# A fused decoder layer: one PSUM bank per selector sum changed, the first weight matrix's sums placed behind the fourth folding, more scaling on ScalarE, one weight load issued earlier

## The chip, the cores and the metric

One core of a Trainium2 chip runs the whole program. The metric is device time in microseconds (us) from start to end of one execution; less is better. TensorE is called PE, VectorE DVE, ScalarE ACT, GpSimd POOL, and SyncE, which issues most of the transfers, SP.

## What is computed

One decoder layer on `x` of shape (4, 512, 512), in float32, in three residual steps:

```
x = x + L0_attn(layernorm(x))            # a linear recurrence with decay (32 heads, 8 key and 16 value channels)
x = x + L0_xattn(layernorm(x), ctx_512)  # attention over 64 context rows, 16 heads, latent weights
x = x + L0_ffn(layernorm(x))             # gate, up, down with ternary weights and 8-bit activations

# recurrence: per head, over time t
ot = r @ (S + bonus * k v^T);   S = S * exp(-exp(w)) + k v^T
# r, w, k, v, g come from x + delta * mus, mus from a low-rank product; group norm, times g * sigmoid(g), @ Wo
# each weight matrix of the ffn
scale = 1 / clip(mean(|w|), 1e-5);   wq = clip(round(w * scale), -1, 1) / scale
```

## The kernel before

The 512 time steps of each of the four sequences are two chunks of 256, so there are eight chunks, numbered 0 to 7. The *front* of a chunk is the first residual step (transpose, low-rank product, the five paths w, k, v, r, g, eight scans, the norm, `wo`), the *back* is the other two. A `turn(scan, back, ahead, coming)` is written out for each engine: in one turn the scans of chunk `scan`, the back of the chunk before it, and the projections of the chunk after it (`ahead`) are interleaved by hand, and `coming` is loaded. Each engine works through its own list in order; semaphores alone tie them together. Nine turns run, the third to the sixth of them from a loop (`Fori`) in which semaphore targets are computed in registers.

The first two turns have no back. They do the setup instead:

- **Folding.** The attention weights come in eight pairs of heads, 0 to 7. `fold(pair)` multiplies them: PE works (L523 to L567), ACT empties the banks of the values (L1024 to L1039), DVE those of the scores (L1435), SP ships the results to scratch tensors (`ship`, L388 and L391) and loads pair + 2 (L385). Pairs 0 to 3 lie in the first turn (`fold_now`), 4 to 7 in the second (`quantize_now`).
- **Quantising** the three ffn matrices, 128 x 8192 values each (0 gate, 1 up, 2 down). ACT sums absolute values in eight parts of 1024 columns (`magnitudes`, L1056); one small matmul adds over the partitions (`weight_total`, L581), and DVE makes the scale of it (`total`, L1460 to L1464). Then each value is scaled and rounded by adding a magic number (`scaled_raw`: on DVE L1477, on ACT L1063), clamped to one step either side (`clamped`, DVE L1481) and written as bf16 (`settle`, DVE L1488). DVE's semaphore `wq_done` counts the settled pieces.

The raw values of matrix 0, and later those of matrix 2, lie in one area, which the cross attention, the ffn and two of the replicated value tiles use afterwards; matrix 1's head lies where the score results wait to be shipped (`gv`), its tail where the value results did (`wf`).

Eight PSUM banks are shared; `psum_jobs` lists in what order each is used, and a job waits until the job before it in its bank has been read. In the front, `g` is the gate (two halves, read by `f_gate`: ACT's tanh L1143, DVE L1587), `red` are the selector sums that add the scans' products over the keys (`f_reduce`, PE L682), `rkb` is the bonus term (PE L663, read by ACT L1135), `xT` the transposed next chunk (PE L595). DVE does eight units a chunk: `f_states` (four scans, L1616) and `f_outputs` (L1632). Each unit needs a value tile that SP replicates by four transfers (L418) and POOL multiplies with the keys (L2014). `blend` (DVE L1571) and `add_x` (POOL L2005, DVE L1554 for k) mix a path's input.

## Time and profile before

| | |
|---|---|
| median of 3 runs | 1162.28 us (1160.05 to 1162.68) |
| time of the profiled execution | 1160.59 us |
| its span | 1158.8 us, so 1.8 us lie around it |
| PE | busy 1046.3 us, 90% |
| DVE | busy 885.1 us, 76% |
| ACT | busy 573.0 us, 49% |
| POOL | busy 316.4 us, 27% |
| mean granted TensorE clock | 0.963 of full speed |

The span is cut at the places of the setup: up to about 113 us runs the first turn, to about 230 us the second, and from there the turns that repeat. A row of a timeline gives the start, the busy time, the engine, the line, the operation and how many, and in brackets how long the engine sat idle ahead of it and what it waited for. Times are in us.

### The profile page before, as it was taken

How to read it: one execution, taken by the hardware profiler on the slowest of the kernel's cores; microseconds unless marked ns; L12 is line 12 of the kernel's file. 1: busy time of each engine (PE TensorE's matmuls, PEld its weight loads, DVE VectorE, ACT ScalarE, POOL GpSimd, SP SyncE). 2: the span in 40 equal slices, each digit the busy share in tenths (PEclk: the TensorE clock that was granted, in tenths of full speed). 3: DMA queues.
4: the chain of work that ended last, by engine and by line, in shares of the span. 5: the costliest groups of instructions: out<-in, count | busy, mean ns of one | idle time of the engine just before them, and what ended most of it. 6: DMA issues, size and time to landing. Idle time of an engine off the chain costs nothing.

```text
span 1158.8 us, 15401 instructions
## 1 busy us (share of the span) xinstructions
PE 1046.3 (90%) x5048; PEld 628.8 (54%) x5078; DVE 885.1 (76%) x1503; ACT 573.0 (49%) x1262; POOL 316.4 (27%) x212
## 2 busy tenths in 40 slices
PE   6968988499999999899999999999999999889785
PEld 4546546344674467545763467447744676345444
DVE  3338957997798788787898779877897878756674
ACT  3352457345554456354645464455544564466444
POOL 0015322442215312352045213522154124401000
PEclk9879998799999999999999999999999999989898
DMA  9975977442016300532035202620162006212000
GB/s 338 412 256 156 283 267 294 99 119 74 20 35 166 109 19 20 130 92 91 12 81 145 91 1 55 182 73 19 26 175 104 6 19 149 100 43 73 1 19 19
DMA packets 64147, 126.64 MB, mean 109 GB/s; under 512 B 6336, under 2 KB 39360, under 8 KB 60096
## 3 DMA queue, kind: packets, MB, share of 16 engines
q1 hardware_dynamic: 62048, 110.92, 31.3%
q10 hardware_dynamic: 2016, 14.68, 3.7%
q8 instruction: 44, 0.72, 0.3%
q14 instruction: 39, 0.32, 0.1%
HBM read 71.05 MB, written 20.97 MB: 79 GB/s over the span
## 4 chain that ended last, share of the span: by engine, by line
PE 55%; DVE 22%; issue 9%; ACT 6%; DMA 5%; POOL 2%; SPq 1%; DVEq 0%; ACTq 0%; POOLq 0%
PE bank L499 32%; PE bank L761 4%; DVE work L1616 4%; PE bank L807 3%; PE bank L622 3%; DVE work L1744 3%; DMA work<-in_ffn 2%; PE bank L682 2%; PE bank L513 2%; DVE work L1743 2%; POOL work L2028 1%; DVE st L1753 1%; DVE work L1727 1%; PE bank L798 1%; DVE work L1544 1%
## 5 line engine op out<-in xcount | busy, mean ns | idle before, releaser
L499 PE MATMUL bank<-work,wp 128*128 128x256 f32 (+2 forms) x960 | 225.9, 390 | 4.6 <-DVE work L1544 2.6
L499 PEld LDWEIGHTS bank<-work,wp 128*128 128x128 f32 (+2 forms) x960 | 174.2, 185 | 48.8 <-issue 16.4
L499 PE MATMUL bank<-wf,work 128*128 128x512 bf16 x738 | 169.6, 382 | 14.3 <-issue 7.1
L2005 POOL TENSOR_TENSOR work<-work 128x512 f32<-128x512 f32 x64 | 70.5, 1122 | 388.0 <-DVE work L1571 388.0
L2014 POOL TENSOR_TENSOR work<-work 128x1024 f32<-128x1024 f32 x60 | 144.5, 2412 | 109.4 <-DMA work<-work 109.4
L1616 DVE TENSOR_TENSOR_SCAN work<-bank,work 128x256 f32<-128x256 f32 x240 | 160.6, 733 | 8.1 <-POOL work L2014 1.8
L499 PEld LDWEIGHTS bank<-wf,work 128*128 128x128 bf16 x768 | 72.6, 98 | 106.1 <-issue 9.6
L761 PE MATMUL bank<-gv,work 128*128 128x512 f32 x256 | 119.2, 604 | 2.6 <-ACT work L1189 2.1
L499 PE MATMUL bank<-gv,work 128*128 128x512 f32 x256 | 117.3, 602 | 0.2
L1177 ACT ACTIVATE work<-bank,st 128x64 f32<-128x64 f32 x256 | 76.2, 323 | 70.2 <-DVE st L1677 69.9
L1744 DVE TENSOR_TENSOR work<-work 128x1024 f32<-128x1024 f32 (+1 forms) x80 | 82.1, 1026 | 0.0
L1743 DVE TENSOR_TENSOR work<-work 128x1024 f32<-128x1024 f32 (+1 forms) x80 | 80.6, 1008 | 1.7
L1632 DVE TENSOR_TENSOR work<-work,bank 128x1024 f32<-128x1024 f32 x64 | 78.0, 1219 | 1.7
L807 PE MATMUL bank<-wp,work 128*128 128x128 f32 x512 | 71.6, 290 | 6.8 <-ACT work L1222 6.8
L499 PEld LDWEIGHTS bank<-gv,work 128*128 128x128 f32 x256 | 46.8, 191 | 55.6 <-issue 55.3
L761 PEld LDWEIGHTS bank<-gv,work 128*128 128x128 f32 x256 | 45.6, 190 | 56.0 <-issue 52.1
L807 PEld LDWEIGHTS bank<-wp,work 128*128 128x128 f32 x512 | 65.3, 200 | 11.1 <-ACT work L1222 8.1
L622 PE MATMUL bank<-zx,wp 32*128 32x256 f32 x320 | 66.6, 398 | 2.4 <-DVE work L1571 1.5
L1571 DVE TENSOR_TENSOR work<-bank,work 128x512 f32<-128x512 f32 x80 | 51.0, 684 | 23.0 <-PE bank L499 15.6
L499 PE MATMUL bank<-wp,work 128*128 128x512 f32 x128 | 60.1, 623 | 8.0 <-POOL work L2028 8.0
L1753 DVE TENSOR_REDUCE st<-work 128x1 f32<-128x512 f32 x64 | 42.2, 683 | 31.2 <-ACT work L1228 31.2
L1213 ACT ACTIVATE work<-bank,st 128x512 f32<-128x512 f32 x64 | 43.1, 685 | 44.0 <-PE bank L499 37.6
(162 smaller groups left out, 1548.9 us busy)
## 6 DMA issues: line engine op xcount, KB each, us to landing
work<-work SPq DMA_DIRECT2D x240, 128.0 KB, 2.5
gv<-g_scratch SPq DMA_DIRECT2D x16, 1024.0 KB, 5.7
gv<-v_scratch ACTq DMA_DIRECT2D x14, 1024.0 KB, 5.0
wf<-in_pairs SPq DMA_DIRECT2D x7, 1792.0 KB, 8.6
v_scratch<-wf SPq DMA_DIRECT2D x64, 128.0 KB, 6.6
g_scratch<-gv SPq DMA_DIRECT2D x8, 1024.0 KB, 8.6
xin<-in_x SPq DMA_DIRECT2D x8, 512.0 KB, 3.5
work<-in_ffn SPq DMA_DIRECT2D x1, 4096.0 KB, 27.0
```

The lines of the kernel that those rows point to most:

```text
L499: last = mm(dst, l, r, start=(n == 0), stop=(n == len(pairs_) - 1), **kw)
L622: last = mm(job.bank[:, C * a:C * a + C], wx2[r:r + RLO, k // 4, (2 * j + a) * P:(2 * j + a) * P + P], zx[r:r + RLO, k, :], start=True, st ...
L761: last = mm(job.bank[:], cross(n).aT[i][:, h, :], gv[:, h // 4, h % 4, :], start=(h == 0), stop=(h == 7))
L807: last = mm(ps[:, a * P:a * P + P], hT[:, j % 2, a * P:a * P + P], had, start=True, stop=True)
L1177: last = f(cross(n).et[i][:, XL * head:XL * head + XL], job.bank[:, XL * h:XL * h + XL], ACT.Exp, bias=mx[:, q, h:h + 1], accum_out=sm[:, ...
L1616: last = v.tensor_tensor_scan(S[:, vv, 1:C + 1], decay.bank[:, C * m:C * m + C], vrep(n, u)[:, vv, :], S[:, vv, 0:1], ALU.mult, ALU.add)
L1632: v.tensor_tensor(S[:, :, 0:C], S[:, :, 0:C], r.bank[:, C * m:C * m + C].unsqueeze(1).to_broadcast([P, 4, C]), ALU.mult).then_inc(s["rs_re ...
L1743: v.tensor_tensor(dst[:, g, 0, :], src[:, g, 0, :], src[:, g, 1, :], ALU.add)
L1744: v.tensor_tensor(dst[:, g, 1, :], src[:, g, 0, :], src[:, g, 1, :], ALU.subtract).then_inc(s["bfly"], 1)
L1753: v.tensor_reduce(ypart[:, j:j + 1], yy[:, 512 * j:512 * j + 512], AX.X, ALU.max, apply_absolute_value=True).then_inc(scaled(n, 0)[0], 1)
L2005: g.tensor_tensor(a, a, xT[:, 2 * j:2 * j + 2, 1:C + 1], ALU.add).then_inc(s["mixed"], 1)
L2014: g.tensor_tensor(kv, kv, kT[:, m, :].unsqueeze(1).to_broadcast([P, 4, C]), ALU.mult).then_inc(s["kv_ready"], 1)
```

## The change

It has five parts.

1. In `psum_jobs` the selector sums 0 move from bank 0 to bank 3, the bank of the first half of the gate; `rkb` moves from 3 to 0, `red` 1 from 3 to 0, and the two `xT` swap banks 0 and 2.
2. First turn: ACT sums matrix 0 behind the evictions of `fold(3)`, three parts ahead of the decay and five behind it; PE's `weight_total(0)` stands behind both halves of v. ACT scales all of matrix 0 in two pieces, DVE no longer does.
3. Second turn: ACT scales the last quarter of matrix 1 and, as before, all of matrix 2; the norm statistics of the back (`deviation`, `normalised`, `scale_shift`) move behind the sums. On DVE the blends of w and k stand ahead of the statistics, `f_sums(n, 1)` ahead of `fold(6)`, `total(2)` ahead of the blend of g, and the four pieces of matrix 2 are spread among the two units.
4. SP: matrix 1's tail is loaded ahead of shipping the last scores, and the first part of matrix 2 behind the head of matrix 1.
5. At the start the cosine and sine tables have a transfer of their own, and the context and the first weights stand ahead of the other constants.

```diff
-    front = [(0, "xT", 0), (2, "xT", 1), (0, "z"), ...
+    front = [(2, "xT", 0), (0, "xT", 1), (0, "z"), ...
-             (1, "decay"), (3, "rkb"), (0, "red", 0), (3, "red", 1), (1, "var"), ...
+             (1, "decay"), (3, "red", 0), (0, "rkb"), (0, "red", 1), (1, "var"), ...
@@ SP, start and ship
-            sp.dma_start(wp[:, 0:consts], pack[:, 0:consts]).then_inc(s["const_in"], 16)
             sp.dma_start(cin[:, 0, :], ctx_t).then_inc(s["ctx_in"], 16)
             sp.dma_start(cin[:, 1, :], ctx_roll).then_inc(s["ctx_in"], 16)
+            sp.dma_start(wp[:, 0:trig], pack[:, 0:trig]).then_inc(s["trig_in"], 16)
             sp.dma_start(ring[0][:, 0:PAIR_VALUES], pairs[0, :, 0:PAIR_VALUES]).then_inc(s["first_in"], 16)
+            sp.dma_start(wp[:, trig:consts], pack[:, trig:consts]).then_inc(s["const_in"], 16)
...
+                if pair == NPAIR - 1:
+                    for w in range(2):
+                        sp.wait_ge(s[f"v_out{w}"], 128 * (NPAIR // 2))
+                    load_raw(1, 4096, 8192, "raw1_tail_in")
                 sp.wait_ge(*pair_read(pair, "g11"))
@@ PE, first turn
-                    weight_total(0)
                     pe.wait_ge(s["pack2_in"], 16)
...
                     project(p, "v", ("v", 1), wv, 1, 2)
+                if fold_now:
+                    weight_total(0)
@@ ACT, turn
-                if quantize_now:
-                    magnitudes(2, range(0, 2))
...
                     magnitudes(1, range(0, 4))
-                    deviation(n, sk, "b", 2, 0)
                 if fold_now:
                     fold(2)
-                    magnitudes(0, range(0, 6))
                 if ahead:
                     f_tanh_w(p)
...
                 if quantize_now:
-                    normalised(n, sk, "b", 2, 0, xs[:, scan[1], :, :], cross(n).xn)
+                    scaled_raw(1, RAW[1][3:4])
+                    magnitudes(2, range(0, 2))
                 if ahead:
                     f_projected(p, "k", kT)
                 if fold_now:
                     fold(3)
-                    magnitudes(0, range(6, 8))
+                    magnitudes(0, range(0, 3))
                 if ahead:
                     f_decay(p)
+                if fold_now:
+                    magnitudes(0, range(3, 8))
...
+                if fold_now:
+                    scaled_raw(0, CLAMPED)
+                if quantize_now:
+                    deviation(n, sk, "b", 2, 0)
+                    scaled_raw(2, RAW[2][0:2])
+                    normalised(n, sk, "b", 2, 0, xs[:, scan[1], :, :], cross(n).xn)
+                    scaled_raw(2, RAW[2][2:4])
@@ DVE
+            def quantize(m, j):
+                lo, hi = RAW[m][j]
+                if (m, j) in SCALED:
+                    ve.wait_ge(s["raw_scaled"], SCALED[m, j])
+                else:
+                    scaled_raw(m, lo, hi)
+                clamped(m, lo, hi)
+                settle(m, lo, hi)
...
+            def clamp_first(j):
+                ve.wait_ge(s["raw_scaled"], j + 1)
+                clamped(0, *CLAMPED[j])
...
                 if fold_now:
                     total(0)
-                    scaled_raw(0, 0, 8192)
...
+CLAMPED = [(0, 4096), (4096, 8192)]
+SCALED = {(1, 3): 3, (2, 0): 4, (2, 1): 5, (2, 2): 6, (2, 3): 7}
```

How the lists stand now, at three places. First ACT in the first turn, where `wf<-bank` are the evictions of a folding, `work,st<-work 128x1024` the absolute sums, and L1107 (now L1109) and L1116 (L1118) the tanh of w and the eviction of k. Before:

```order
25 L1024 ACTIVATE wf<-bank 128x512 x2
26 L1056 ACTIVATE work,st<-work 128x1024 x6
27 L1107 ACTIVATE wt<-bank 64x256
28 L1116 ACTIVATE work<-bank 128x512
29 L1028 ACTIVATE work<-bank 128x256
30 L1031 ACTIVATE wf<-bank 128x512
...
34 L1024 ACTIVATE wf<-bank 128x512 x2
35 L1056 ACTIVATE work,st<-work 128x1024 x2
36 L1122 ACTIVATE work<-bank,wp 128x256
37 L1123 ACTIVATE work<-bank,wp 128x256
38 L1116 ACTIVATE work<-bank 128x512 x2
39 L1130 ACTIVATE bank<-work 128x512
40 L1143 ACTIVATE work<-bank 128x512 x2
```

and now:

```order
25 L1026 ACTIVATE wf<-bank 128x512 x2
26 L1109 ACTIVATE wt<-bank 64x256
27 L1118 ACTIVATE work<-bank 128x512
28 L1030 ACTIVATE work<-bank 128x256
...
33 L1026 ACTIVATE wf<-bank 128x512 x2
34 L1058 ACTIVATE work,st<-work 128x1024 x3
35 L1124 ACTIVATE work<-bank,wp 128x256
36 L1125 ACTIVATE work<-bank,wp 128x256
37 L1058 ACTIVATE work,st<-work 128x1024 x5
38 L1118 ACTIVATE work<-bank 128x512 x2
39 L1132 ACTIVATE bank<-work 128x512
40 L1065 ACTIVATE work<-work,wp,st 128x4096 x2
41 L1145 ACTIVATE work<-bank 128x512 x2
```

No absolute sum stands ahead of the evictions of `fold(3)` any more, and two scalings of 4096 columns stand ahead of the gate's tanh. Next DVE at the end of the second turn, from the last quarter of matrix 1 on (`wf<-wf`); L1612 and L1616 are a unit's states, L1632 its outputs, L1587 the gate. Before:

```order
124 L1477 TENSOR_SCALAR wf<-wf,st 128x2048
125 L1481 TENSOR_SCALAR wf<-wf 128x2048
126 L1488 TENSOR_SCALAR wf<-wf 128x2048
127 L1460 TENSOR_REDUCE st<-bank 128x1
...
130 L1481 TENSOR_SCALAR work<-work 128x2176
131 L1488 TENSOR_SCALAR wf<-work 128x2176
132 L1481 TENSOR_SCALAR work<-work 128x2048
133 L1488 TENSOR_SCALAR wf<-work 128x2048
134 L1612 TENSOR_REDUCE work<-carry 128x4
...
138 L1587 SCALAR_TENSOR_TENSOR work<-work,bank 128x512
```

and now:

```order
124 L1486 TENSOR_SCALAR wf<-wf 128x2048
125 L1493 TENSOR_SCALAR wf<-wf 128x2048
126 L1534 RECIPROCAL st<-st 128x2
127 L1536 SCALAR_TENSOR_TENSOR st<-st 128x2
128 L1486 TENSOR_SCALAR work<-work 128x2176
129 L1493 TENSOR_SCALAR wf<-work 128x2176
130 L1619 TENSOR_REDUCE work<-carry 128x4
...
134 L1486 TENSOR_SCALAR work<-work 128x2048
135 L1493 TENSOR_SCALAR wf<-work 128x2048
136 L1594 SCALAR_TENSOR_TENSOR work<-work,bank 128x512
```

The scaling of the last quarter is gone, the total of matrix 2 stands further ahead, and one piece of matrix 2 stands inside the first unit. Last SP in the second turn (`in_ffn` are the raw weights, `v_scratch` and `g_scratch` the shipping of the last pair). Before:

```order
46 L378 DMA work<-in_ffn 128x3072
47 L388 DMA v_scratch<-wf 64x512 x8
48 L391 DMA g_scratch<-gv 128x4x512
49 L378 DMA wf<-in_ffn 128x4096
50 L378 DMA gv<-in_ffn 128x4096
51 L378 DMA work<-in_ffn 128x5120
```

and now:

```order
47 L389 DMA v_scratch<-wf 64x512 x8
48 L379 DMA wf<-in_ffn 128x4096
49 L396 DMA g_scratch<-gv 128x4x512
50 L379 DMA gv<-in_ffn 128x4096
51 L379 DMA work<-in_ffn 128x3072
52 L379 DMA work<-in_ffn 128x5120
```

The tail of matrix 1 passed the last scores, and the first part of matrix 2 fell behind the head of matrix 1. In PE's list the loop body also has 20 more rows of register arithmetic, since the banks' use counts changed; ACT's list has the like.

## Rows read from the trace of the kernel before

**Rows 1.** PE's waits, whole span: line, releaser, us in total, times, longest.

```profile
PE bank L682 <- DVE work L1587: 16.9, 2, 13.6
PE bank L513 <- ACT wf L1031: 9.2, 1, 9.2
```

**Rows 2.** Windows: length, busy PE, PEld, DVE, ACT, POOL, granted clock, DMA share, GB/s.

```profile
72.00:76.00 4.00, 3.43 (x4) 1.17 (x4) 0.00 (x0) 1.27 (x4) 0.00 (x0) 0.50 0.02 6
220.00:224.00 4.00, 0.00 (x0) 0.00 (x0) 3.90 (x7) 2.20 (x2) 0.00 (x0) 0.50 0.36 81
500.00:800.00 300.00, 287.92 (x1394) 168.56 (x1402) 245.82 (x430) 150.73 (x347) 94.49 (x65) 0.99 0.26 76
```

**Rows 3.** Timeline of PE, first turn, fold(1) and then from fold(3) on.

```profile
27.18 1.94 PE L513 MATMUL bank<-wf 128*128 128x512 f32 x4
33.90 3.84 PE L499 MATMUL bank<-work,wp 128*128 128x256 f32 x16
...
72.57 3.78 PE L513 MATMUL bank<-wf 128*128 128x512 f32 x4 [9.22 <-ACT wf L1031]
82.29 1.13 PE L653 MATMUL bank<-wt,wp 128*128 128x256 f32 x4
85.52 7.15 PE L499 MATMUL bank<-work,wp 128*128 128x256 f32 x32
95.47 12.29 PE L499 MATMUL bank<-work,wp 128*128 128x256 f32 x48 [0.88 <-DVE work L1571]
110.98 0.64 PE L682 MATMUL bank<-work,wp 128*32 128x256 f32 x8 [3.23 <-DVE work L1587]
```

**Rows 4.** Timeline of ACT, first turn.

```profile
63.97 1.06 ACT L1056 ACTIVATE work<-work 128x1024 bf16<-128x1024 f32 x1 [10.02 <-DMA work<-in_ffn]
65.15 1.06 ACT L1056 ACTIVATE work<-work 128x1024 bf16<-128x1024 f32 x1
92.71 0.60 ACT L1116 ACTIVATE work<-bank 128x512 f32<-128x512 f32 x1 [2.86 <-PE bank L499]
```

**Rows 5.** Timelines of SP, POOL and DVE, end of the first turn.

```profile
93.33 2.60 SPq L418 DMA_DIRECT2D xs<-work  x4
97.89 3.73 POOL L2014 TENSOR_TENSOR xs<-xs,work 128x1024 f32<-128x1024 f32 x1 [1.12 <-DMA xs<-work]
101.65 2.68 DVE L1616 TENSOR_TENSOR_SCAN work<-bank,work,xs 128x256 f32<-128x256 f32 x4 [2.12 <-POOL xs L2014]
110.26 0.66 DVE L1587 SCALAR_TENSOR_TENSOR work<-work,bank 128x512 f32<-128x512 f32 x1
```

**Rows 6.** Timeline of PE, second turn: the variance ahead of fold(7).

```profile
150.21 1.79 PE L694 MATMUL bank<-work,wp 128*64 128x256 f32 x8 [2.05 <-ACT work L1148]
```

**Rows 7.** Timelines of SP, then ACT: the last shipping and matrix 1's loads.

```profile
167.05 0.38 SPq L391 DMA_DIRECT2D g_scratch<-gv  x1
167.55 0.43 SPq L378 DMA_DIRECT2D wf<-in_ffn  x1
172.29 0.35 SPq L378 DMA_DIRECT2D gv<-in_ffn  x1
...
177.50 1.06 ACT L1056 ACTIVATE work<-wf 128x1024 bf16<-128x1024 f32 x1 [7.42 <-DMA wf<-in_ffn]
182.38 1.06 ACT L1056 ACTIVATE work<-gv 128x1024 bf16<-128x1024 f32 x1 [0.19 <-DMA gv<-in_ffn]
```

**Rows 8.** Timelines, end of the second turn: DVE, then ACT and POOL.

```profile
205.59 1.74 DVE L1477 TENSOR_SCALAR wf<-wf,st 128x2048 f32<-128x2048 f32 x1
215.38 2.05 DVE L1481 TENSOR_SCALAR work<-work 128x2176 f32<-128x2176 f32 x1 [2.27 <-ACT work L1063]
...
213.15 4.19 ACT L1063 ACTIVATE work<-work,wp,st 128x2176 f32<-128x2176 f32 x2 [9.87 <-DVE st L1464]
208.24 3.33 POOL L2014 TENSOR_TENSOR work<-work 128x1024 f32<-128x1024 f32 x1
```

**Rows 9.** Instructions of line 1488 on `wf<-wf`: ns min/median/max, first and last start.

```profile
L1488 DVE TENSOR_SCALAR wf<-wf x2: 1227/2240/3254, 201.4 to 209.4; 128x2048 bf16<-128x2048 f32 x2
```

More of the change, by code:

```diff
@@ L1062, in scaled_raw @@
                     a = raw_cols(m, lo, hi)
-                    f(a, a, ACT.Identity, bias=magic, scale=wrs[:, m:m + 1]).then_inc(s["raw2_scaled"], 1)
+                    f(a, a, ACT.Identity, bias=magic, scale=wrs[:, m:m + 1]).then_inc(s["raw_scaled"], 1)
             def deviation(n, t, side, per, k):
@@ L1868, in turn @@
                     f_scan(n, b, h, range(7, 8))
+                if scan:
+                    f_sums(n, 1)
                 if quantize_now:
                     fold(6)
-                if scan:
-                    f_sums(n, 1)
                 if ahead:
@@ L1899, in turn @@
                     f_out(n, b, h)
+                    if quantize_now:
+                        blend(p, "w")
+                        blend(p, "k")
+                        add_x(p, "k")
                     for i in range(CT):
@@ L1908, in turn @@
                     fold(1)
-                if ahead:
+                if ahead and not quantize_now:
                     blend(p, "w")
@@ L1958, in turn @@
                 if quantize_now:
-                    quantize(1, 6144, 8192)
-                    total(2)
-                    last_quantized(0)
-                    last_quantized(1)
+                    quantize(1, 3)
+                    scale_shift(n, sk, "b", 2, 0)
+                    quantize(2, 0)
                 elif coming:
@@ L2078 @@
 SCORES = [(0, 0), (1, 0), (0, 1), (1, 1)]
-LAST_RAW = [(0, 2176), (4096, 6144), (2176, 4096), (6144, 8192)]
-SETTLED = {piece: j + 1 for j, piece in enumerate([(0, 0), (0, 3072), (0, 7168), (1, 0), (1, 2048), (1, 4096), (1, 6144)]
-                                                  + [(2, lo) for lo, _ in LAST_RAW])}
-ASUMS = [8, 18, 24]
+RAW = [[(0, 3072), (3072, 7168), (7168, 8192)],
+       [(0, 2048), (2048, 4096), (4096, 6144), (6144, 8192)],
+       [(0, 2176), (4096, 6144), (2176, 4096), (6144, 8192)]]
+CLAMPED = [(0, 4096), (4096, 8192)]
+SETTLED = {piece: j + 1 for j, piece in enumerate([(m, lo) for m in range(3) for lo, _ in RAW[m]])}
+SCALED = {(1, 3): 3, (2, 0): 4, (2, 1): 5, (2, 2): 6, (2, 3): 7}
+ASUMS = [8, 16, 24]
 SMALL = {"qs": 4, "ysc0": 15, "ysc1": 24}
```

65 lines of the change are left out of this document (27 added, 38 removed).

## The prediction

> **What bounds the kernel now.** I read the table of busy times first: PE is busy for 90% of the span, so the 10% in which it is idle are what a re-ordering can win. The view of waits says where they are. Two waits stand out [rows 1]: PE waits once for 9.2 us in a folding (L513) for an eviction by ACT, and twice, 16.9 us together, at the selector sums (L682) for DVE's reading of the gate; the longer of the two is 13.6 us. Both lie in the two turns of the setup. In the turns that repeat there is nothing of that size: from 500 to 800 us PE is busy for 287.9 of 300 us at a clock of 0.99 [rows 2]. So what the setup saves is carried to the end as a shift, since nothing in the repeating turns starts by a clock of its own, and what the change does to the repeating turns can only be small.
>
> Then the timelines of the two places. At 63.35 us (72.57 less 9.22) PE stands in `fold(3)`, whose tiles ACT has not evicted [rows 3]. ACT is not busy: it has sat idle for 10.02 us on the raw values of matrix 0, which land at 63.97, with `fold(3)`'s evictions behind six sums in its list. It then needs 1.18 us for each part (65.15 less 63.97) [rows 4]. When PE goes on, it goes at half clock, 0.50 [rows 2]. The second place is the end of the second turn, where DVE quantises while PE has nothing to do: 3.90 of 4 us busy against 0.00 from 220 to 224 [rows 2]. There a microsecond off DVE is a microsecond off the program.
>
> **Part 1, the first turn.** ACT now evicts `fold(3)` before it touches matrix 0. The same stretch of `fold(1)`, from the first values to the end, took 6.7 us at full clock (33.90 less 27.18), so `fold(3)` ends at 63.35 + 6.7 = 70.1 instead of 82.3 [rows 3]. From there to the end of the blend's wait took PE 82.29 to 94.6 = 12.3 us before, and nothing in it is new: it ends at 82.4. Gain so far 12.2 us.
>
> What could be late instead? ACT: last eviction of `fold(3)` at about 68.7, three sums (3.5), the decay (0.9), five sums (5.9): 79. The first half of v is then evicted at about 79.6, the second when PE has it, at 80.7, 12 us before the old 92.71 [rows 4]. The raw values are in at 64, five microseconds before they are asked for. `weight_total(0)` comes at 80.2, with its sums done at 79. Scaling costs ACT 4.19 us for 4224 columns [rows 8], so 8.1 us for 8192, about 81.4 to 89.6; PE fills the gate's first half near 91 (80.1 plus what it took before from the end of v), so ACT is free just in time. DVE loses the scaling of 8192 columns. Its first clamp can start at 85.5 and must be over before the first scan. That scan hangs on v's eviction by way of SP and POOL, 101.65 less 93.31 = 8.3 us [rows 4, 5], so it comes at 89.0. The clamp of 4096 columns needs between 2.5 us (twice a settling of 2048 [rows 9]) and 3.9 (by 2.05 us for 2176 columns [rows 8]), so it fits with 1 us to spare or costs 0.4. From the first scan to the reading of the gate's second half, 110.26 less 101.65 = 8.6 us: 97.7 instead of 110.26, 12.6 us earlier.
>
> Here the bank of the selector sums 0 matters. PE waited 3.23 us at 110.98 for this reading [rows 3]. Now the sums need only the gate's first half and are done ahead of it, and `rkb`, in bank 0, waits for the second half. That takes 0.6 us of sums out of the path. Part 1 together: 12.6 + 0.4 to 0.6, **13.0 us**. The bounds are 9.2 (the stall alone is won, the rest meets another wait) and 15.
>
> In the repeating turns the bank does nothing: there PE's own list ends with 16 matmuls of `k_down`, and the whole kernel has only 16.9 - 13.6 - 3.2 = 0.1 us of this wait outside the setup [rows 1, 3]. Its cost there is register arithmetic, 20 rows in PE's loop body passed twice, 40 in all; at 0 to 50 ns each not hidden it is 0 to 2 us. I take 0.5. The swapped `xT` half waits for `f_sums(n, 1)`; two matmuls of the attention and four transposes lie over it.
>
> **Part 2, the second turn.** With `f_sums(n, 1)` ahead of `fold(6)`, the variance no longer waits 2.05 us for ACT's square [rows 6]; the transposes end earlier and `f_sums` itself needs the last selector sums, so 0.6 us stay: **1.4 us** (0 to 2.05).
>
> The transfers: the last scores are shipped at 167.05, the tail of matrix 1 starts at 167.55, the head at 172.29, when the shipping has landed, and they are there at 177.5 and 182.3 [rows 7]. Two transfers of 2 MB come 4.9 us apart, and they land in the order of their issue: the queue is full. Issued ahead of the scores, the tail lands earlier, but the head, which must wait for the shipping, keeps its place or gets 1 us. ACT sums the tail first and then needs the head. So **0.5 us** (-2 to 2). The Trainium skill (DMA: Bandwidth & Descriptors, Two DMAs through the same engine are not ordered) says that the descriptors within one queue of one DMA engine start in order; the landings 4.9 us apart agree. By that rule the shipping comes 2 us later behind the tail's 2 MB, which is the lower bound of this term.
>
> The first part of matrix 2 comes behind the head: 1.5 MB, 3.7 us at that pace, at about 186. ACT asks for it at about 190, so it is covered with 4 us.
>
> On DVE, from the scale of matrix 1 to the last piece: the scaling of matrix 1's last quarter, 1.74 us, goes to ACT, and the wait of 2.27 us for ACT's first scaling of matrix 2 goes, since the total stands some 8 us further ahead [rows 8]; that ACT starts only after the square root's table and the deviation still leaves it a lead of about 1 us. **4.0 us** (0 if ACT is late there again, 8 with what follows). Then there is a slow instruction: the same settling took 1.23 us at 201.4 and 3.25 at 209.4 [rows 9], while POOL had its product from 208.24 to 211.57 [rows 8]. If no DVE instruction meets a product any more, 2 us, or 4 with a second such case, come on top; I take none. The Trainium skill (SBUF — State Buffer, Who interferes with whom) says that VectorE and GpSimd share a port pair as an exclusive lock, and that the loser is blocked for the whole instruction; the row agrees, 2.0 us late beside a product. By that rule the 2 us move to another piece, since the products stay where they are, and the sum stays as it is; without it the sum would be 2 to 4 us better.
>
> **The clock.** PE's wait is now shorter at the gate (13.6 less some 4), but it is split: short waits ahead of the selector sums, `rkb` and `fold(4)`. In the wait at 220 to 224 the granted clock was 0.50, the 1.2 GHz level [rows 2]; the 3.23 us at 110.98 had cost nothing visible, since the sums that followed took 0.64 us as elsewhere [rows 3]. Should `fold(4)` run at that level for its first stretch, it costs up to 9.7 - 6.7 = 3.0 us by the two foldings. I take 1.
>
> **The start.** 256 KB and 64 KB instead of 457 KB and 256 KB stand ahead of the first weights, so PE may begin up to 1 us earlier, but it then waits for the second part of them, which has the same bytes ahead of it. Nothing.
>
> **The sum** is 13.0 + 1.4 + 0.5 + 4.0 - 0.5 - 1 = 17.4 us off the profiled execution's 1160.59: 1143.2. That execution lies 1.7 us below the median of the runs shown and inside their spread, so I say **1143**.
>
> **Rivals.** (a) *The second turn gives nothing*: ACT has the scalings, the deviation, a norm and two table loads in one line ahead of the gate's tanh, and if DVE waits there as it did, or the port takes its toll, only part 1 and the 1.4 are left: 1160.6 - 13.0 - 1.4 + 1.5 = about 1148. For it speaks ACT's lead of only 1 us; against, that ACT was idle for 9.87 us at this place [rows 8]. 0.20. (b) *The first turn's stall moves*: v's eviction, behind eight sums, makes the first scan late. Only 9.2 us or less are won there, 1152. Against it stands ACT's count above. 0.08. (c) *The port's 4 us vanish and the clock stays up*: 1160.6 - 17.4 - 4 - 1 = about 1138. 0.15. (d) *Slower*: the first two sums of matrix 2 stand ahead of ACT's evictions of k and the decay; if their transfer, now last in the queue, is late, PE's second half of v, the gate and everything behind wait for it one for one. It is expected at 186 against 190; it would have to come at about 212 to make the program slower than before, 26 us late, which is more than the 10 us that any 2 MB took [rows 7]. 0.02. (e) *No change*, since the stall is hidden by a wait on DVE that I read wrongly: 0.02. My own case has 0.53, with a range of its own from 1140 to 1147.
>
> **The numbers.** The range runs from 1135 to 1151: it takes in (a), most of (c) and leaves out (b), (d), (e). Within 0.2%, 2.3 us, is what a measurement of this kernel can't tell from no change. Faster has 0.96, within 0.2% 0.02, slower 0.02.
>
> **What would show it.** PE's wait at L513 for ACT is gone, and `fold(3)` takes about 6.7 us at full clock. The first selector sums start near 95 and `fold(4)` near 100. The head of matrix 1 lands some 15 us earlier than before. PE's wait at the gate in the second turn falls from 13.6 to 5 to 9 us, and the first scan of the third turn starts 17 to 20 us earlier. From then on the two traces run in parallel. I am wrong if a new wait of more than 3 us shows in the first turn on ACT's v or on the clamp, if DVE waits for ACT's scaling, or if the repeating turns come out longer by more than 1 us each.

## The result and the profile after

The changed kernel takes 1150.24 us (median of 4 runs, 1145.57 to 1152.06), against 1161.87 for the kernel before on the same chip (4 runs, 1160.05 to 1162.68): a ratio of 0.9896, with a 95% interval from 0.9864 to 0.9928. It is faster by 11.6 us. Forecast were 1143 us and a gain of 17.4 on the profiled execution. The profiled execution after took 1150.76 us with a span of 1148.9, so 9.8 us less than the one before. Lines moved by one to eleven: L513 is now L514, L663 is L664, L682 is L683, L1481 is L1486, L1488 is L1493, L1587 is L1594, L1616 is L1623, L1632 is L1639, L2014 is L2025.

First the waits that answer to [rows 1]. PE's waits of the whole span, the same columns:

```profile
PE bank L683 <- DVE work L1639: 11.7, 8, 5.3
PE bank L582 <- ACT work L1058: 7.4, 1, 7.4
PE bank L683 <- DVE work L1594: 5.3, 2, 3.9
PE bank L664 <- DVE work L1594: 3.7, 2, 2.8
```

The 9.2 us for ACT's evictions are gone, and the waits for DVE's reading of the gate fell from 16.9 to 9.0 us: 5.3 at the selector sums, and 3.7 that moved to `rkb` (L664), as the change of banks had it. But the longest wait for DVE's `f_outputs` (L1639) is now 5.3 us instead of 1.4, and PE waits 7.4 us for the sums of matrix 1 where it waited 2.3.

The first turn, which answers to [rows 3]. Timeline of PE:

```profile
48.49 3.56 PE L514 MATMUL bank<-wf 128*128 128x512 f32 x4
64.84 1.94 PE L514 MATMUL bank<-wf 128*128 128x512 f32 x4
71.56 1.13 PE L654 MATMUL bank<-wt,wp 128*128 128x256 f32 x4
96.64 0.64 PE L683 MATMUL bank<-work,wp 128*32 128x256 f32 x8 [1.41 <-DVE work L1594]
100.11 2.05 PE L664 MATMUL bank<-work,wp 128*128 128x256 f32 x4 [2.83 <-DVE work L1594]
103.10 1.22 PE L524 MATMUL bank<-work,wf 128*128 128x256 f32 x2
```

The row at 64.84 stands where the row with the wait of 9.22 us stood; from it to the end of `fold(3)` it is 71.56 less 64.84 = 6.7 us, at full clock (granted 1.00), as forecast. The same place was reached at 82.29 before, 10.7 us later. `fold(4)` begins at 103.10 instead of 113.18, 10.1 us earlier. Most of what is missing from 13 us stands in two rows at the lower clock: at 48.49 four matmuls of `fold(2)` took 3.56 us (granted 0.54) where the other rows of this form took 1.94, and at 100.11 `rkb` took 2.05 (granted 0.50 from 100 to 104), against 1.13 at L663 before.

ACT's and DVE's part of it, timelines of ACT and then DVE:

```profile
80.13 0.58 ACT L1118 ACTIVATE work<-bank 128x512 f32<-128x512 f32 x1
81.75 0.60 ACT L1118 ACTIVATE work<-bank 128x512 f32<-128x512 f32 x1 [1.05 <-PE bank L500]
82.98 7.48 ACT L1065 ACTIVATE work<-work,wp,st 128x4096 f32<-128x4096 f32 x2
...
86.80 2.29 DVE L1486 TENSOR_SCALAR work<-work 128x4096 f32<-128x4096 f32 x1 [0.45 <-ACT work L1065]
91.35 2.68 DVE L1623 TENSOR_TENSOR_SCAN work<-bank,work,xs 128x256 f32<-128x256 f32 x4 [2.13 <-POOL xs L2025]
```

V's halves are evicted at 80.13 and 81.75 (forecast 79.6 and 80.7), the scaling takes 7.48 us (8.1), and the first clamp takes 2.29 (2.5 to 3.9) and hides under the wait for POOL. The first scan is at 91.35, 10.3 us before the old 101.65 [rows 5], where 89.0 was forecast.

The end of the second turn is where it went otherwise. Timelines of DVE and then POOL, which answer to [rows 8]:

```profile
203.85 2.68 DVE L1623 TENSOR_TENSOR_SCAN work<-bank,work 128x256 f32<-128x256 f32 x4
215.89 1.15 DVE L1486 TENSOR_SCALAR work<-work 128x1920 f32<-128x1920 f32 x1
217.08 3.19 DVE L1493 TENSOR_SCALAR wf<-work 128x1920 bf16<-128x1920 f32 x1
220.19 3.37 DVE L1486 TENSOR_SCALAR work<-work 128x2048 f32<-128x2048 f32 x1
223.59 3.25 DVE L1493 TENSOR_SCALAR wf<-work 128x2048 bf16<-128x2048 f32 x1
227.01 2.68 DVE L1623 TENSOR_TENSOR_SCAN work<-bank,work 128x256 f32<-128x256 f32 x4
...
216.43 9.33 POOL L2025 TENSOR_TENSOR work<-work 128x1024 f32<-128x1024 f32 x3 [8.90 <-DMA work<-work]
```

And the same two engines in the kernel before:

```profile
221.33 2.67 DVE L1616 TENSOR_TENSOR_SCAN work<-bank,work 128x256 f32<-128x256 f32 x4
230.97 3.25 DVE L1481 TENSOR_SCALAR work<-work 128x1920 f32<-128x1920 f32 x1
...
237.98 2.68 DVE L1616 TENSOR_TENSOR_SCAN work<-bank,work 128x256 f32<-128x256 f32 x4
...
225.57 2.34 POOL L2014 TENSOR_TENSOR work<-work 128x1024 f32<-128x1024 f32 x1 [9.29 <-DMA work<-work]
230.85 2.34 POOL L2014 TENSOR_TENSOR work<-work 128x1024 f32<-128x1024 f32 x1 [0.33 <-DMA work<-work]
```

The first scan of the first unit comes 17.5 us earlier (221.33 to 203.85), just as the sum wanted. Then 6.5 us are lost: the third turn's first scan comes only 11.0 us earlier (237.98 to 227.01). The last two pieces of matrix 2 took 7 us before, from 230.97 to 237.98, one of the four instructions slow. Now they take 11.1 us, from 215.89 to 227.01, three of the four slow: 4.1 us. The other 2.4 are no loss, since the second piece now stands inside the first unit and no longer ahead of it. The slow ones lie beside POOL's three products. Before, the products ran beside the scans and only the last met a piece.

### The profile page after: what moved, and what is told of

Read it like the earlier page. It is cut to its first block, busy times and chain, and to the rows that moved or that the text cites. A ratio compares the mean times of both kernels' runs of the same rounds, so it can differ in the third digit from the quotient of the medians.

```text
span 1148.9 us, 15510 instructions
## 1 busy us (share of the span) xinstructions
PE 1051.1 (91%) x5078; PEld 630.3 (55%) x5078; DVE 881.3 (77%) x1501; ACT 583.2 (51%) x1265; POOL 319.1 (28%) x212
## 4 chain that ended last, share of the span: by engine, by line
PE 58%; DVE 21%; issue 9%; ACT 5%; DMA 3%; POOL 2%; SPq 1%; DVEq 0%; ACTq 0%; POOLq 0%
PE bank L500 34%; PE bank L762 4%; DVE work L1623 4%; PE bank L623 4%; PE bank L808 4%; DVE work L1751 3%; PE bank L683 2%; PE bank L514 2%; DVE work L1750 2%; POOL work L2039 1%; DVE st L1760 1%; DVE work L1734 1%; PE bank L799 1%; DVE work L1551 1%; DVE work L1639 1%
## 5 line engine op out<-in xcount | busy, mean ns | idle before, releaser
L500 PE MATMUL bank<-wf,work 128*128 128x512 bf16 x768 | 176.1, 382 | 10.8 <-issue 4.9
L2025 POOL TENSOR_TENSOR work<-work 128x1024 f32<-128x1024 f32 x60 | 146.4, 2445 | 109.6 <-DMA work<-work 109.6
L1623 DVE TENSOR_TENSOR_SCAN work<-bank,work 128x256 f32<-128x256 f32 x240 | 160.6, 733 | 7.4 <-POOL work L2025 1.1
L762 PE MATMUL bank<-gv,work 128*128 128x512 f32 x256 | 119.2, 604 | 2.1 <-ACT work L1191 2.1
L500 PE MATMUL bank<-gv,work 128*128 128x512 f32 x256 | 120.9, 617 | 0.1
L1639 DVE TENSOR_TENSOR work<-work,bank 128x1024 f32<-128x1024 f32 x64 | 78.0, 1219 | 1.7
L808 PEld LDWEIGHTS bank<-wp,work 128*128 128x128 f32 x512 | 65.1, 199 | 11.1 <-ACT work L1224 8.1
```

Source lines behind the costliest of these rows:

```text
L500: last = mm(dst, l, r, start=(n == 0), stop=(n == len(pairs_) - 1), **kw)
L762: last = mm(job.bank[:], cross(n).aT[i][:, h, :], gv[:, h // 4, h % 4, :], start=(h == 0), stop=(h == 7))
L808: last = mm(ps[:, a * P:a * P + P], hT[:, j % 2, a * P:a * P + P], had, start=True, stop=True)
L1623: last = v.tensor_tensor_scan(S[:, vv, 1:C + 1], decay.bank[:, C * m:C * m + C], vrep(n, u)[:, vv, :], S[:, vv, 0:1], ALU.mult, ALU.add)
L1639: v.tensor_tensor(S[:, :, 0:C], S[:, :, 0:C], r.bank[:, C * m:C * m + C].unsqueeze(1).to_broadcast([P, 4, C]), ALU.mult).then_inc(s["rs_re ...
L2025: g.tensor_tensor(kv, kv, kT[:, m, :].unsqueeze(1).to_broadcast([P, 4, C]), ALU.mult).then_inc(s["kv_ready"], 1)
```

## Experiments

Each was timed in five rounds against the kernel before on its own chip; ratios are to that kernel, and are not quite the ratios of the medians. The four kernels under the next heading share a chip. So do the two under "The first turn alone" with the banks alone and the old place of `f_sums`, and so do the remaining four.

### The changed kernel again, and the place of the second piece

The changed kernel unaltered:

> The changed kernel once more, unaltered, so that the next three have it on the same chip. Every theory expects 0.990 of the time before, about 1150 us. The end of the second turn should read as in its first profile: the last two pieces of matrix 2 take about 11 us on DVE (215.9 to 226.8) where four instructions of 1.2 us each would take 4.8, and POOL's three products lie beside them in one stretch of 9.3 us.

Measured: 1148.82 us, ratio 0.9916 (0.9894 to 0.9937). The two measurements together put the gain at about 11 us. The profiled execution has a span of 1144.1, 4.8 less than the first. Timelines of PE, DVE and POOL:

```profile
47.54 1.94 PE L514 MATMUL bank<-wf 128*128 128x512 f32 x4
99.88 1.22 PE L524 MATMUL bank<-work,wf 128*128 128x256 f32 x2
...
212.44 3.19 DVE L1493 TENSOR_SCALAR wf<-work 128x1920 bf16<-128x1920 f32 x1
215.55 3.38 DVE L1486 TENSOR_SCALAR work<-work 128x2048 f32<-128x2048 f32 x1
...
211.74 9.39 POOL L2025 TENSOR_TENSOR work<-work 128x1024 f32<-128x1024 f32 x3 [10.33 <-DMA work<-work]
```

With the same program `fold(2)` now ran at 1.94 us and `fold(4)` began at 99.88, 3.2 us earlier than in the first profile and 13.3 earlier than before. But 13.3 us is not what the short first turn is always worth: in the 11 profiles of kernels that have it whole, `fold(4)` began between 98.33 and 104.29, at 102.0 in the mean, 11.2 us before the old 113.18, and two of those in which `fold(2)` ran at full clock had it only at 101.86 and 102.10. The slow pieces are there again, to a hundredth of a microsecond: they are no accident.

Then the second piece of matrix 2 back ahead of both units:

```diff
                     quantize(2, 0)
+                    quantize(2, 1)
...
-                if quantize_now:
-                    quantize(2, 1)
                 if ahead:
                     f_gate(p, 0)
```

> The changed kernel, with the second piece of matrix 2 settled directly behind the first, ahead of both units, where the kernel before had it. Theory A (what was lost at the end of the second turn was lost to POOL's products, which run beside the last two pieces): the products wait for this second piece, so they come about 7 us earlier, beside the units' scans, and most of the last two pieces' instructions fall back to 1.2 us; the first scan of the third turn comes 4 to 6 us earlier than in the changed kernel, and the time is about 1145. Theory B (the last pieces are slow in themselves, or their wait for ACT is what is slow): they stay at 3.2 us each and the time stays at 1150. Theory C (PE becomes the bound at this place, so DVE's time there is hidden): pieces at 1.2 us, but the time stays within 2 us of 1150.

Measured: 1146.56 us, 0.9878 (0.9852 to 0.9903). Timelines of DVE and POOL:

```profile
203.69 3.40 DVE L1486 TENSOR_SCALAR work<-work 128x2048 f32<-128x2048 f32 x1
218.16 3.29 DVE L1486 TENSOR_SCALAR work<-work 128x1920 f32<-128x1920 f32 x1
...
222.57 1.22 DVE L1486 TENSOR_SCALAR work<-work 128x2048 f32<-128x2048 f32 x1
...
203.59 2.41 POOL L2024 TENSOR_TENSOR work<-work 128x1024 f32<-128x1024 f32 x1 [2.36 <-DMA work<-work]
218.09 2.35 POOL L2024 TENSOR_TENSOR work<-work 128x1024 f32<-128x1024 f32 x1 [0.39 <-DMA work<-work]
```

Theory A's mechanism, but less of it than expected. The products ran beside the scans again, and of the last two pieces' four instructions one is slow instead of three. But the moved piece met another product (203.59), so from the first scaled piece to the third turn's first scan 24.05 us remain of 25.94 (201.17 to 225.22, against 201.07 to 227.01): 1.9 us, not 4 to 6. The ratio is the better one, but its interval meets that of the unaltered kernel.

Products made late, the wait alone changed:

```diff
-                            sp.wait_ge(s["wq_done"], SETTLED[2, 4096])
+                            sp.wait_ge(s["wq_done"], len(SETTLED))
```

> The changed kernel, with SP's transfer for the third unit of the scans (and so POOL's three products behind it) waiting for all pieces of matrix 2 instead of the second one. Theory A: no product lies beside the last pieces, so each of their four instructions takes 1.2 us instead of 3.2 to 3.4, and DVE is done with them about 6 us earlier; but the first scan of the third turn then waits for its product, some 8 us behind the last piece, so it starts at about 229 instead of 227 and the time is 1150 to 1152. Theory B (the pieces are slow in themselves): they stay at 3.2 us, the product comes 8 us behind them, and the time is about 1158.

Measured: 1149.93 us, 0.9923 (0.9902 to 0.9945), close to theory A's 1150 to 1152 and far from theory B's 1158. Timeline of DVE:

```profile
211.67 1.15 DVE L1486 TENSOR_SCALAR work<-work 128x1920 f32<-128x1920 f32 x1
...
215.18 1.23 DVE L1493 TENSOR_SCALAR wf<-work 128x2048 bf16<-128x2048 f32 x1
223.21 2.67 DVE L1623 TENSOR_TENSOR_SCAN work<-bank,work 128x256 f32<-128x256 f32 x4 [6.73 <-POOL work L2025]
```

This is the sharpest of the runs: not one instruction on DVE differs, only when POOL runs, and the last two pieces are fast (the two instructions left out took 1.16 and 1.22 us). Theory B, that they are slow in themselves, is out. The 6.4 us gained (4.7 us for the two pieces, 211.67 to 216.4, instead of 11.1) are spent on the wait of 6.73 us for the product, so this run shows what slows the pieces, and not what the program would gain without it.

All pieces ahead of both units:

```diff
                     quantize(2, 0)
+                    quantize(2, 1)
+                    quantize(2, 2)
+                    quantize(2, 3)
```

(and no other place has them).

> The changed kernel, with all four pieces of matrix 2 settled ahead of both units. Theory A: the first product can start only some 5 us behind the second piece, when all pieces are done, so none meets one; all eight instructions take 1.2 to 1.3 us, and the first scan of the third turn comes at about 221 instead of 227: 1144. PE's wait for the gate's first half grows by what the pieces take there (about 7 us), but DVE's line as a whole is shorter by 6. Theory C (PE bounds this place): the wait of PE moves ahead of the selector sums and is not given back, 1150 or above. Against theory A would be new slow instructions elsewhere, at the gate or the outputs beside a product.

Measured: 1147.69 us, 0.9909 (0.9883 to 0.9936). The profile is the best of all, a span of 1140.2, and the third turn's first scan comes 4.7 us before that of the unaltered kernel on this chip (217.71 against 222.39). One piece met a product. PE's wait for the gate grew to 12.09 us and the one for L1639 left the place. Then DVE waits 1.44 us for PE, and at PE's first eight matmuls of the form `128*64 128x256` in the third turn (252.73 against 255.07) 2.3 of the 4.7 us are left: with DVE's list shorter, PE bounds the place in part, as theory C had it. The times don't confirm it: their interval holds the changed kernel's.

### The first turn alone

```diff
@@ PE
-                    weight_total(0)
                     pe.wait_ge(s["pack2_in"], 16)
...
+                if fold_now:
+                    weight_total(0)
@@ ACT
                     fold(2)
-                    magnitudes(0, range(0, 6))
...
                     fold(3)
-                    magnitudes(0, range(6, 8))
+                    magnitudes(0, range(0, 3))
                 if ahead:
                     f_decay(p)
+                if fold_now:
+                    magnitudes(0, range(3, 8))
```

> The kernel before, with one part of the change: in the first turn ACT sums matrix 0 behind the evictions of the fourth folding and PE adds the sums behind both halves of v. DVE still scales matrix 0, and all else is as before. By the first step of the forecast PE's wait of 9.2 us is gone and the folding runs at full clock. What is left of it at the fifth folding depends on DVE: its scaling of 8192 columns (four times 1.74 us, 7 us) now comes only when the later sums are in, close ahead of the first scan. If that scaling is in the way, the fifth folding starts about 10 us earlier and the time is about 1150; if DVE has the room, 12.5 us and 1148. Rival, that the stall only moves to v's eviction: under 9 us, 1152 or more.

Measured: 1152.2 us, 0.9921 (0.9899 to 0.9944). By the ratio this is 9.2 us off the 1162.53 of its chip; by the trace `fold(4)` begins at 106.49, 6.7 us earlier than before, where about 10 or more were expected. The row of PE that tells it:

```profile
86.21 13.05 PE L499 MATMUL bank<-work,wp 128*128 128x256 f32 x48 [4.66 <-DVE work L1573]
```

DVE's scaling of matrix 0 stands ahead of the blend of r (L1573), and PE waits 4.66 us for that blend instead of 0.88, and then runs a part of the projections at the low clock (granted 0.50 from 86.2 to 90; 13.05 us for 48 matmuls, 10.60 in the changed kernel). DVE is in the way, ahead of the first scan already.

With ACT scaling matrix 0 as well:

```diff
+                if fold_now:
+                    scaled_raw(0, CLAMPED)
@@ DVE
-                    scaled_raw(0, 0, 8192)
...
-                    clamped(0, 0, 4096)
+                    clamp_first(0)
```

> The run before, and ACT scales matrix 0 too: together the first turn's part of the change, with the second turn, the transfers, the banks and the start as before. Theory A (what the change won, it won in the first turn, and the second turn gave back what it gained): fifth folding 12 us earlier, time about 1148, and so within 2 us of the changed kernel's. Theory B (the second turn does contribute): the time is 3 us or more above the changed kernel's, 1152 or more.

Measured: 1147.7 us, 0.9896 (0.9871 to 0.9922). That is the changed kernel's ratio to the fourth digit, with nothing of the second turn, the transfers, the banks or the start. By the ratios ACT's scaling is worth 2.9 us of the 12.1 (0.9921 less 0.9896, of 1162.53), with intervals that overlap; the traces say it more clearly: `fold(4)` begins at 102.26 here and at 106.49 in the run before, though `fold(2)` ran at the low clock only here (3.54 us against 1.94). Theory A: the rest of the change, together, is worth nothing that these times can tell, and the third turn's first scan is at 226.62 here, at 227.01 in the first profile of the changed kernel.

### The other parts, one by one

The banks alone, on the kernel before:

```diff
-    front = [(0, "xT", 0), (2, "xT", 1), (0, "z"), ...
+    front = [(2, "xT", 0), (0, "xT", 1), (0, "z"), ...
-             (1, "decay"), (3, "rkb"), (0, "red", 0), (3, "red", 1), ...
+             (1, "decay"), (3, "red", 0), (0, "rkb"), (0, "red", 1), ...
```

> The kernel before with the change of PSUM banks alone. In the first turn the selector sums 0 no longer wait for the gate's second half, which takes their 0.6 us out of the path (-0.6); the repeating turns have 40 more rows of register arithmetic on PE (0 to +2 us). Expected 1159 to 1161. If in the two setup turns the sums' earlier start also splits PE's wait so that the clock stays up, 1158; if the clock falls in a place where it did not before, 1162.

Measured: 1159.28 us, 0.9983 (0.9966 to 1.0), at the near edge of the expectation. And the old banks in the changed kernel, the same edit reversed:

> The changed kernel with the old PSUM banks. In the profiles so far the stretch from the third turn's first scan to the end took 919.6, 917.2 and 920.8 us with the old banks, and 921.7 to 923.4 with the new ones; two turns within the loop differ by 0.13 us each (122.35 against 122.22), and the rest lies where the loop's body starts anew, where a turn takes 3.1 to 4.8 us more with the old banks and 4.6 to 6.6 us more with the new. Theory A (the banks cost 2 to 3 us in the repeating turns, and give less than 1 in the setup): 1147, and the turn with the loop's return takes 125 to 127 us. Theory B (the banks are neutral and the differences are each execution's own): 1149 to 1150, with a return of 127 to 129. Theory C (the banks give 0.6 us as forecast, and cost nothing): 1150.

Measured: 1145.51 us, 0.9854 (0.983 to 0.9877), the lowest median and ratio of all kernels run, from 4 runs. A turn with the loop's return, by the rows of one same matmul a turn apart. Timelines of PE, the changed kernel and then the one with the old banks:

```profile
407.27 1.94 PE L500 MATMUL bank<-work,wp 128*64 128x256 f32 x8
535.75 1.94 PE L500 MATMUL bank<-work,wp 128*64 128x256 f32 x8
```

```profile
407.03 1.94 PE L500 MATMUL bank<-work,wp 128*64 128x256 f32 x8
533.46 1.94 PE L500 MATMUL bank<-work,wp 128*64 128x256 f32 x8
```

That is 128.48 against 126.43 us. In all profiles the turn took 124.9 to 127.0 us with the old banks (six: 125.3, 127.0, 125.4, 126.4, 124.9, 126.6, mean 125.9) and 125.3 to 129.0 with the new (eight: 128.5, 128.3, 127.3, 129.0, 126.9, 127.4, 126.9, 125.3, mean 127.5). One window shows where such a difference lies. The changed kernel's first profile, the same columns as in [rows 2]:

```profile
460.00:468.00 8.00, 7.08 (x37) 5.75 (x38) 6.14 (x11) 2.54 (x3) 5.32 (x2) 0.79 0.24 53
```

and with the old banks:

```profile
460.00:468.00 8.00, 7.34 (x45) 5.29 (x47) 7.55 (x12) 2.54 (x3) 5.00 (x2) 1.00 0.35 79
```

PE waits some 2 us twice at this place whichever the banks; behind the first wait the clock fell in the one profile (0.79) and not in the other (1.00). So theory A's figures came out, but its mechanism is not shown. The execution that was profiled is the slowest of the four (1150.58), and from the third turn's first scan to the end it took 921.8 us (227.02 to 1148.8), against 921.9 in the changed kernel (227.01 to 1148.9): most of what the turn with the return saved, a later one took (124.0 us against 122.5). And the two experiments on the banks don't agree: by the one the new banks gain 0.2% on the kernel before, by the other they lose about 0.5% on the changed one. What the banks are worth stays open, between a gain of 2 us and a loss of 5 to 7.

The old place of the last sums of the scans:

```diff
-                if scan:
-                    f_sums(n, 1)
                 if quantize_now:
                     fold(6)
+                if scan:
+                    f_sums(n, 1)
```

> The changed kernel with DVE's last sums of the scans (second half) back behind the seventh folding. The forecast gave this move 1.4 us (0 to 2.05), so 1150.5 against 1149; the waits of PE should show the variance late by about 2 us again. If what followed it was bound by the transfers of matrix 1, the seventh folding is late but the first quantising is not, and the time does not change.

Measured: 1149.0 us, 0.989 (0.9867 to 0.9912). The trace has the delay: the third turn's first scan is at 230.04 against 227.01 in the first profile of the changed kernel, whose first scan of all is at the same place (91.54 and 91.35). That is 2.8 us, twice the forecast. But one trace doesn't carry it: from the start of `fold(4)` to DVE's first scaling of matrix 1 this run took 76.7 us, and the run with the second piece early, which has `f_sums` ahead, took 76.3. The stretch from `fold(4)` to the variance says more: 36.5 us in the mean of the nine profiles with `f_sums` ahead (35.1 to 37.7), 37.7 in that of the five with it behind (37.0 to 38.2), so 1.2 us. PE's wait for the variance did not come back: it waits 0.96 us at the transposes ahead of it instead, 0.29 in the changed kernel. The times neither confirm nor refute any of this.

The old place of the tail's load:

```diff
@@ SP, ship
-                if pair == NPAIR - 1:
-                    ...
-                    load_raw(1, 4096, 8192, "raw1_tail_in")
@@ SP, turn
                     ship(7)
+                    ...
+                    load_raw(1, 4096, 8192, "raw1_tail_in")
```

> The changed kernel with the load of matrix 1's tail back behind the shipping of the last scores. The forecast gave this move 0.5 us (-2 to 2). In the profile of the changed kernel the shipping took 8.5 us from its issue behind the tail instead of 5.2, so the head was issued later after it, and it landed 10.9 us earlier than before, as much as the shipping moved. Theory A: with the tail back the shipping lands 3 us earlier, the head is issued 3 us earlier but behind the tail, and lands at the same time within 1 us; the time stays at 1149 to 1150. Theory B: the head lands 2 us later or more, ACT's sums end later, 1151 or more.

Measured: 1148.18 us, 0.9887 (0.9865 to 0.9908). Timelines of SP and ACT in the changed kernel, which answer to [rows 7], then in this run:

```profile
153.12 0.36 SPq L379 DMA_DIRECT2D wf<-in_ffn  x1
155.70 0.38 SPq L396 DMA_DIRECT2D g_scratch<-gv  x1
164.17 0.35 SPq L379 DMA_DIRECT2D gv<-in_ffn  x1
...
161.58 1.06 ACT L1058 ACTIVATE work<-wf 128x1024 bf16<-128x1024 f32 x1 [4.55 <-DMA wf<-in_ffn]
171.53 1.06 ACT L1058 ACTIVATE work<-gv 128x1024 bf16<-128x1024 f32 x1 [5.25 <-DMA gv<-in_ffn]
```

```profile
155.54 0.38 SPq L392 DMA_DIRECT2D g_scratch<-gv  x1
160.60 0.35 SPq L379 DMA_DIRECT2D gv<-in_ffn  x1
...
166.18 1.06 ACT L1057 ACTIVATE work<-wf 128x1024 bf16<-128x1024 f32 x1 [9.30 <-DMA wf<-in_ffn]
171.05 1.06 ACT L1057 ACTIVATE work<-gv 128x1024 bf16<-128x1024 f32 x1 [0.18 <-DMA gv<-in_ffn]
```

The tail lands 4.6 us earlier when it is first, the shipping behind it takes 8.5 us to land instead of 5.1 and so holds the head's issue, and the head lands 15.8 us behind the shipping's issue in the one (171.53 less 155.70) and 15.5 in the other. Theory A: the order of the three is worth nothing that shows. The head is what everything waits for, and the bytes ahead of it are the same. The Trainium skill (DMA: Bandwidth & Descriptors, Two DMAs through the same engine are not ordered) says that descriptors within one queue of one DMA engine start in order, and the trace agrees: the shipping, issued 2.6 us behind 2 MB, landed 3.4 us later for it.

### Combinations

All pieces early with the old banks:

> The changed kernel with the old PSUM banks and with all four pieces of matrix 2 settled ahead of both units. Both theories in one: the products meet one piece at most (4 us off, as the profile with the new banks showed) and the repeating turns are without the register arithmetic and its return (2 to 3 us off). About 1144 if both hold, 1146 to 1147 if only the first does, 1149 if neither. If it is below the changed kernel by more than 0.2% it is the better version.

Measured: 1149.61 us, 0.9895 (0.9872 to 0.9917). Neither gain shows. Timelines of PE, then DVE:

```profile
224.31 1.08 PE L683 MATMUL bank<-work,wp 128*32 128x256 f32 x8 [15.97 <-DVE work L1594]
...
212.16 3.25 DVE L1493 TENSOR_SCALAR wf<-work 128x2048 bf16<-128x2048 f32 x1
233.13 0.69 DVE L1684 TENSOR_REDUCE st<-bank 128x8 f32<-128x512 f32 x1 [3.48 <-PE bank L500]
```

With the old banks the selector sums 0 wait for the gate's second half, behind all four pieces: 15.97 us. PE's list is then so late that DVE waits 3.48 us for PE, so the place has a new bound. Two pieces met a product besides. By these traces the banks and the place of the pieces are not additive: with the new banks PE starts on its list one half of the gate earlier, and with all pieces ahead of the gate it is PE that is late. That this is what the time shows is argued and not shown.

All three edits:

> The last two edits and the first: old PSUM banks, all pieces of matrix 2 ahead of both units, and the tail's load back behind the last scores. If the place of the tail is worth nothing, it is the same time as without that edit (about 1144 to 1147), within 1 us; if the tail's early load was worth its half microsecond or more, it is later by that.

Measured: 1147.15 us, 0.9873 (0.9852 to 0.9894), from 5 runs. It has the same two edits and the tail back, and is 2.5 us under the run above in the medians, with intervals that overlap: no difference shown. By the times the version to keep is the changed kernel with the old banks; its interval (to 0.9877) lies wholly under that of the second measurement of the changed kernel (from 0.9894), though not under that of the first, on another chip. It meets the intervals of the second piece early (from 0.9852) and of all three edits, and its trace gives no reason for the gain.

## Why the prediction held, and where its size was off

The direction and the first place were right, and the time lies in the range, but within 1 us of its upper end, and outside the 1140 to 1147 of the prediction's own case. The gain was about 11 us, not 17.4. What the second turn was to give did not come, which was rival (a), with a chance of 0.20. The range held because it was drawn to take that rival in; the sum itself missed by 7 us.

- **Part 1, 13.0 us.** The mechanism was right, the size some 2 us too large. It was 10.1 in the first profile, 13.3 in the second, 11.2 in the mean of 11 profiles, and 12.1 by the times of the run that has this part alone. In the first profile `fold(3)`'s end came 1.5 us later than forecast and v's evictions 0.5 and 1.1, all of it less than the 1.6 that `fold(2)`'s low clock took. POOL's product took 4.38 us there instead of 3.73 (3.72 in the second profile). One step of the sum is wrong by itself: 8.3 us runs from the end of v's eviction (93.31), but was added to its start (80.7), so the first scan was put 0.6 us too early. And 94.6 is where the wait for the blend begins and not its end, which is at 95.47; this leaves the gain of 12.2 as it is. ACT's scaling is needed: without it `fold(4)` began 4.2 us later.
- **`f_sums` ahead, 1.4 us.** About that: 1.2 us between the means of the profiles with and without it, 1.3 in the first profile (75.8 us from `fold(4)` to the first scaling of matrix 1 before, 74.5 after); by the times open.
- **Transfers, 0.5.** 0. The mechanism was as written. The head of matrix 1 came 10.9 us earlier (182.38 to 171.53), as much as the shipping moved, and not the 15 that stand among the signs.
- **DVE in the second turn, 4.0 us: the term that was mis-sized.** It measured about -0.4. From DVE's first scaling of matrix 1 to the third turn's first scan it took 48.98 us before (189.00 to 237.98) and 49.4 after (177.59 to 227.01). What was to go did go: up to the first unit's scan it gained 6.1 us on top of what came before (17.5 less the 11.4 at the first scaling), of which 2.4 are the second piece's, which only moved. That leaves 3.7, of 4.0 forecast. The toll of 2 us at 209.40 moved, as forecast, to another instruction beside the same product (its row stands at the end of this section). But the last two pieces paid 4.1 us more. The sentence that failed is "the 2 us move to another piece, since the products stay where they are, and the sum stays as it is". The first two products stayed where they were in the order. The third and the two behind it did not: they wait for the settling of the second piece, by SP's wait on `SETTLED[2, 4096]`. The change moved that piece from ahead of the units (settled at 221.1) into the first unit (210.8), that is from before the units' scans to behind the first of them, and so these products moved from beside the scans to beside the last pieces. A DVE instruction of 1.2 us beside a product takes 3.2 to 3.4. One was met before, at the end, and three are met after. I had read the order for DVE and had not followed the piece's settling through SP's transfer to POOL.
- **The clock, -1 us.** It was about that. In the first profile the stretch behind the split waits took 2.7 us more than before (`rkb` 0.9, the last sums 0.4, the first six matmuls of `fold(4)` 1.4), and the 48 matmuls of the projections took 1.7 less (10.60 instead of 12.29). The 1.6 us more in `fold(2)`, where nothing was changed, are a spread of the executions and not a term of the change.
- **Registers, -0.5.** The turns inside the loop take 122.35 us instead of 122.22, so 0.13 each: right. The turn with the loop's return took 1.6 us more with the new banks in the mean, with ranges that overlap; whether they cause it stays open. From the third turn's first scan to the end it is 920.8 us before and 921.9 after.
- **Together.** As measured, 11.2 + 1.2 + 0 - 0.4 less 1.1 for the turns that repeat is 10.9 us, and the times say about 11.
- **The rivals.** (a), 1148, had named both reasons for a second turn that gives nothing: that DVE waits for ACT, and that the port takes its toll. It was the port; of DVE's wait for ACT's scaling of matrix 2 nothing is left in the changed kernel's profile. (c), that the port's 4 us vanish, is the opposite of what happened. (b) fell with v's eviction at 80.13, (d) with raw values that came in time.

The toll that moved as forecast, beside the first product, stands in a row of the changed kernel, the instructions of one line (ns min/median/max); the longest is the one at 199.01, beside a product that ran from 197.82 for 3.31 us:

```profile
L1536 DVE SCALAR_TENSOR_TENSOR st<-st x24: 160/161/2133, 22.0 to 1074.0; 128x2 f32<-128x2 f32 x24
```

Of 24 instructions on two columns half took 0.16 us or less and this one 2.13. The Trainium skill (SBUF — State Buffer, Who interferes with whom) says that VectorE and GpSimd lock each other out of the shared pair when VectorE runs in a mode with two ports or reads two operands from SBUF, and not when it reads one outside such a mode. The rows agree: this instruction and the pieces pay, and the scans of the units, with one operand in a bank, take 2.67 to 2.68 us beside a product and without one.

## What to carry to other kernels

When an instruction is moved, follow not only what waits for it but what its semaphore sets free on engines off the critical path, and ask beside what that work will now run. Price each such overlap on the engine that bounds the place, at 2 us here for each product; a bound for "it moves elsewhere" must count how many can be met at once. And measure a change of several parts by its parts: here one part has the gain of the whole as far as the times can tell, and in the rest what one step won another lost.

## What was not expected of the hardware

- Product and piece slow one another. Alone a product of 128x1024 took 2.34 to 2.37 us and a piece 1.15 to 1.23; three products beside three pieces took 9.33 us, 3.1 each, and the pieces 3.19, 3.37 and 3.25.
- The same program, executed again, had its clock fall in one stretch or not: `fold(2)`'s four matmuls took 1.94 us in eight profiles and 3.4 to 3.7 in six (1.94 and 3.56 in the two of the changed kernel), and this alone puts `fold(3)` 1.6 us later. The times of one kernel spread over 4 to 9 us; how much of that such stretches make, no run shows. So an effect under 3 us needs the trace beside the times, and more than one trace.
